# The second token chunk's first normalisation moved to GpSimd, and the last seven sums of two expert outputs moved to TensorE

**Profile.** How to read it: one execution, slowest core, us unless ns; L and a number is a source line. 1 busy time by engine, 2 the same in 40 slices (tenths; PEclk the granted TensorE clock), 3 DMA queues, 4 the chain that set the end, 5 groups by cost and what they waited for, 6 DMA issues and landing times.

```text
span 505.6 us, 14869 instructions
## 1 busy us (share of the span) xinstructions
PE 449.2 (89%) x4187; PEld 344.1 (68%) x4187; DVE 397.0 (79%) x1369; ACT 299.7 (59%) x871; POOL 354.4 (70%) x494
## 2 busy tenths in 40 slices
PE   4669999999999899989999999789999979999980
PEld 4235656676666566657566666469989979999970
DVE  7889998878978877886787788876876766565787
ACT  1245667767767766666757656547655535656640
POOL 1234678777789998988888888855777767545560
PEclk9898999999999999999999999889999979999995
DMA  8400001111112121112110011013223332222836
GB/s 305 98 21 12 23 16 53 41 54 42 41 52 59 49 65 42 59 54 60 31 30 28 23 38 34 28 46 80 75 76 75 84 109 81 78 69 67 264 123 187
DMA packets 35663, 35.04 MB, mean 69 GB/s; under 512 B 6413, under 2 KB 29424, under 8 KB 35456
## 3 DMA queue, kind: packets, MB, share of 16 engines
q1 hardware_dynamic: 28096, 20.40, 15.1%
q0 software_dynamic: 4320, 8.47, 5.0%
q10 hardware_dynamic: 3168, 5.23, 3.2%
HBM read 18.72 MB, written 11.61 MB: 60 GB/s over the span
## 4 chain that ended last, share of the span: by engine, by line
PE 55%; DVE 16%; POOL 12%; issue 9%; ACT 3%; DMA 2%; ACTq 2%; DVEq 1%; SPq 1%; POOLq 0%
PE SS L1720 10%; PE O L1731 5%; PE M L1731 5%; PE O L1577 5%; POOL expert_in L761 4%; PE PV L1532 3%; PE SX L1528 3%; PE SX L1553 3%; PE M L1631 3%; PE M L1633 3%; PE TA L1603 2%; PE O L1565 2%; POOL gg L781 2%; DVE Pm L983 2%; POOL k L703 2%
## 5 line engine op out<-in xcount | busy, mean ns | idle before, releaser
L636 ACT ACTIVATE Pm<-SS,smallt 128x128 f32<-128x128 f32 x284 | 81.4, 369 | 59.0 <-PE SS L1720 46.9
L825 POOL DMA_INDIRECT expert_out<-kp,state x71 | 73.3, 1033 | 46.8 <-DVE kp L1352 35.5
L1720 PE MATMUL SS<-zT_all 128*128 128x128 f32 x568 | 76.0, 277 | 0.0
L1720 PEld LDWEIGHTS SS<-zT_all 128*128 128x128 f32 x568 | 70.2, 195 | 0.0
L983 DVE TENSOR_TENSOR Pm<-SX,cst 128x1024 f32<-128x1024 f32 x32 | 39.1, 1222 | 12.5 <-PE SS L1553 11.7
L1577 PE MATMUL O<-Pm,vs 128*17 128x128 f32 x1024 | 48.7, 282 | 0.0
L546 ACT ACTIVATE nt<-x_all,nshift,nrs 128x128 f32<-128x128 f32 x56 | 27.3, 488 | 30.8 <-POOL nshift L723 30.8
L1577 PEld LDWEIGHTS O<-Pm,vs 128*17 128x17 f32 x1024 | 19.6, 97 | 34.3 <-issue 33.0
L703 POOL TENSOR_TENSOR k<-ex,rk 128x256 f32<-128x256 f32 x32 | 20.5, 640 | 31.3 <-DVE rk L950 29.9
L1731 PE MATMUL M<-w2T,Pm 128*128 x280 | 38.3, 281 | 3.9 <-ACT Pm L636 3.9
L1731 PE MATMUL O<-w2T,Pm 128*128 x288 | 39.3, 280 | 2.5 <-ACT Pm L636 2.0
(11 more groups left out here) (284 smaller groups left out, 1253.1 us busy)
## 6 DMA issues: line engine op xcount, KB each, us to landing
state<-expert_in SPq DMA_DIRECT2D x71, 65.0 KB, 1.9
kp<-k SPq DMA_DIRECT2D x32, 112.0 KB
x_all<-in_x_dram SPq DMA_DIRECT2D x8, 256.0 KB, 6.7
w1T<-in_W1T_dram SPq DMA_DIRECT2D x8, 256.0 KB, 3.0
w2T<-in_W2T_dram SPq DMA_DIRECT2D x8, 256.0 KB, 3.4
y_all<-expert_out ACTq DMA_DIRECT2D x4, 512.0 KB, 4.9
out_dram<-x_all SPq DMA_DIRECT2D x6, 256.0 KB
expert_out<-kp,state POOLq DMA_INDIRECT x71, 2.7
```

The lines of the kernel that those rows point to most:

```text
L636: act.activation(hT[:, u % 2, k, :], S[u % 2][:, k * P:(k + 1) * P], ACT.Gelu, bias=smallt[:, bass.ds(e * 4 + k + SM_B1, 1)]).then_inc(s[" ...
L825: pool.indirect_dma_start(Y, bass.IndirectOffsetOnAxis(ap=xt[:, t % AHEAD_ROWS, D + 1:D + 2].bitcast(I32), axis=0), ys[:, u, :], None, bou ...
L1720: ins = pe.matmul(S[u % 2][:, k * P:(k + 1) * P], w1s[:, u % 4, k * P:(k + 1) * P], xT[:, u % 4, :], start=True, stop=True)
```

**Starting point.**

| what | value |
| --- | --- |
| median of 3 runs | 507.63 us (507.29 to 508.1) |
| the profiled execution's own time | 507.53 us |
| its span in the profile | 505.6 us |
| TensorE busy | 449.2 us (89%) |
| VectorE busy | 397.0 us (79%) |
| GpSimd busy | 354.4 us (70%) |
| ScalarE busy | 299.7 us (59%) |
| mean granted TensorE clock | 0.967 |

**Reference program.**

```
mod = (silu(c) @ wmod) -> sa, ca, ga, sb, cb, gb   # per batch; |ga|, |gb| at least 0.25
h = layernorm(x) * (1 + ca) + sa
x = x + ga * attention(h)      # 16 heads, softmax over the 16 features of a head for q and k,
                               # causal, normalised by the row sum; its inputs are layernorm(h)
h = layernorm(x) * (1 + cb) + sb
x = x + gb * ffn(h)            # 8 experts, the two best of each token, weighted by a softmax of
                               # their logits; gelu(h @ W1 + b1) @ W2 + b2
```

**Patch.** GpSimd does all of the first normalisation of chunk 1 but its statistics: the scaling, in place of `first_norm(1, sq)`, the multiplication and the addition of `modulate_chunk(1, sq)`, and the second scaling, in place of `second_norm(1, sq)`. VectorE keeps the second statistics of chunk 1 and does them in step 0 of the loop, behind `masked(0, 1)`. VectorE makes silu(c) (`cR`, `cE`, `cS`, `cB`) ahead of chunk 0's statistics. At the end, for pieces 3 to 9, TensorE adds both choices by two multiplications with the identity into a PSUM bank of each piece, and VectorE multiplies the bank by the gate.

```diff
+        def late_sum(i):
+            bank = (PV, PA, S0, TA, TD, S1, M)[i - 3]
+            return bank[:, 0:(B if i < KNOWN else 2) * D].rearrange("p (b d) -> p b d", d=D)
@@ GpSimd
             first_power(1, "a_ve", "a_rs")
+            def scaled(source, r_ready, done):
+                pool.wait_ge(s[r_ready], 2)
+                for b in range(B):
+                    pool.tensor_scalar(zt[:, b, :], source[:, b, :], mv[:, 1, b, 0:1], rstd[:, 1, b:b + 1],
+                                       ALU.subtract, ALU.mult).then_inc(s[done], 1)
+            pool.wait_ge(s["a_zT"], 1)
+            scaled(x_all[:, B:2 * B, :], "a_rs", "a_y")
...
                 if n > 0 and not last:
                     affine_sums(n - 1, (b - 1) % B)
+                if n == 0:
+                    first_power(1, "a_ve2", "a_rs2")
+                    scaled(zt, "a_rs2", "a_z")
                 if n + 2 < NT:
                     keys(n + 2)
...
             keys(0)
             silu(0, 0)
-            first_power(1, "a_ve2", "a_rs2")
+            pool.wait_ge(s["a_y"], 2 * B)
+            pool.wait_ge(s["mc"], 3)
+            pool.tensor_tensor(zt[:, :, :], zt[:, :, :], mod[:, :, D:2 * D], ALU.mult).then_inc(s["a_m"], 1)
             keys(1)
+            pool.wait_ge(s["a_m"], 3)
+            pool.tensor_tensor(zt[:, :, :], zt[:, :, :], mod[:, :, 0:D], ALU.add).then_inc(s["a_m"], 1)
@@ VectorE
-            dve.wait_ge(s["x_in0"], 16)
-            layernorm_sums(0, lambda b: x_all[:, b, :], "a_st", "a_mv", "a_ve")
-
-            dve.wait_ge(s["ce"], 1)
+            dve.wait_ge(s["sigE"], 1)
             dve.tensor_scalar_add(cR[:, :], cE[:, :], 1.0).then_inc(s["cr"], 1)
...
             dve.tensor_copy(cB[:, :, :], bcast(cS[:, :], P)).then_inc(s["cr"], 1)
+            dve.wait_ge(s["x_in0"], 16)
+            layernorm_sums(0, lambda b: x_all[:, b, :], "a_st", "a_mv", "a_ve")
             first_norm(0, ya)
...
                 masked(n, 1)
+                if n == 0:
+                    dve.wait_ge(s["a_m"], 4)
+                    layernorm_sums(1, lambda b: zt[:, b, :], "a_st2", "a_mv2", "a_ve2")
                 if n + 2 < NT:
                     front1(n + 2, (b + 2) % B)
...
             front1(0, 0)
-            first_norm(1, sq)
             front2(0, 0)
             front1(1, 1)
             queries(0, 0)
-            modulate_chunk(1, sq)
...
             front3(0, 0)
             front2(1, 1)
-            second_norm(1, sq)
...
-                if part == 0:
+                if part == 0 and i >= 3:
+                    dve.wait_ge(s["o_p"], i - 2)
+                    until(dve, s["o_x"], i - 1)
+                    dve.tensor_tensor(scaled, late_sum(i), mod[:, lo:lo + n, 5 * D:], ALU.mult).then_inc(s["o_v"], 2)
+                if part == 0 and i < 3:
...
-                if part == 1:
+                if part == 1 and i < 3:
@@ TensorE, behind the expert tiles
+            def add_outputs(i):
+                c, lo, n = (i, 0, B) if i < KNOWN else (*LATE[i - KNOWN], 2)
+                for choice in range(2):
+                    ins = pe.matmul(late_sum(i), ident, output(c, choice)[:, lo:lo + n, :], start=choice == 0, stop=choice == 1)
+                ins.then_inc(s["o_p"], 1)
+
+            pe.wait_ge(s["f_h"], 4 * FT)
+            pe.wait_ge(s["f_xT"], FT)
+            for i in range(3, KNOWN):
+                pe.wait_ge(s[f"o_ld{i}"], 16)
+                add_outputs(i)
+            pe.wait_ge(s["f_yb"], FT)
+            for i in range(KNOWN, KNOWN + len(LATE)):
+                pe.wait_ge(s[f"o_ld{i}"], 16)
+                add_outputs(i)
```

More of the change, by code:

```diff
@@ L298, in build @@
         S = (S0, S1)
-        names = ("w w_k w_c w_mod w_modr w_wo x_in0 x_in1 x_in2 sigE sigR ce cr mp mc mcb mg fold bp bc1 half_ok g1 "
+        names = ("w w_k w_c w_mod w_modr w_wo x_in0 x_in1 x_in2 sigE sigR cr mp mc mcb mg fold bp bc1 half_ok g1 "
                  "a_st a_mv a_ve a_rs a_y a_m a_st2 a_mv2 a_ve2 a_rs2 a_z a_zT a_za "
@@ L307, in build @@
                  "tile meta padd "
-                 "f_xp f_xT f_ws f_m1 f_h f_m2 f_yb f_y o_v o_x "
+                 "f_xp f_xT f_ws f_m1 f_h f_m2 f_yb f_y o_v o_p o_x "
                  + " ".join(f"f_xt{u}" for u in range(AHEAD_ROWS)) + " " + " ".join(f"f_sc{u}" for u in range(RING)) + " " + " ".join(f"o_ld{c}" for c in range(KNOWN + len(LATE))))
@@ L475, in _ @@
             act.wait_ge(s["w_c"], 16)
-            act.activation(cE[:, :], cT, ACT.Exp, scale=-1.0).then_inc(s["ce"], 1)
+            act.activation(cE[:, :], cT, ACT.Exp, scale=-1.0).then_inc(s["sigE"], 1)
             act.activation(hexp[:, :], hv[:, 0, :], ACT.Exp, scale=-1.0).then_inc(s["sigE"], 1)
@@ L913, in _ @@
             modulate_chunk(0, ya)
-            dve.wait_ge(s["sigE"], 2)
+            dve.wait_ge(s["sigE"], 3)
             dve.tensor_scalar_add(sig[:, 0, :], hexp[:, :], 1.0).then_inc(s["sigR"], 1)
```

**Estimate beforehand.** The prediction took VectorE's order to bind in front of the loop and VectorE's additions of the late pieces at the end. Gains of 1.1 us at the start and 0.5 us in the tail, 1.6 us, gave 506.1 us, range 504.3 to 508.5.

**After the run.** Slower: a run takes 1.1% more time than it did.

| what | after |
| --- | --- |
| median of 4 runs | 514.21 us (511.74 to 515.73) |
| ratio to before | 1.0109, 95% interval [1.0076, 1.0143] |
| the profiled execution's own time | 515.73 us |
| its span | 513.9 us |
| VectorE busy | 392.9 us (4.1 less) |

A forecast was written before the change was run, and what follows sets the result against it.

The forecast's parts named there:

- kf of tile 0 near 27.5 once chunk 1's modulation is off VectorE: In front of the loop: kf starts near 27.5 instead of 29.43, and scores and masked(0, 1) follow about 2.5 us earlier.
- Tile 1's qw 1.1 us earlier: At the loop's start: statistics behind masked(0, 1) give 1.4 us back, so qw, at 38.37 before, comes some 1.1 us earlier.
- These 1.1 us reach the end: From tile 1's qw through the loop: the start's 1.1 us counted in full in the 1.6 us total gain.
- GpSimd has room for four scalings, 1.6 us: Before tile 0's keys GpSimd idled 3.11 us; four scalings estimated at 1.6 us from 0.62 us for 128x256.
- Moving silu(c) ahead gains nothing: In front of the loop: no gain, because the statistics that silu(c) now precedes then bind VectorE.
- The tail gains 0.5 us: After the last scatter: with sums on TensorE, the last addition ends near 502.8 instead of 503.37, 0.5 us gained.
- Strongest way to slower: the lower clock level in the tail, 510.2 us: TensorE's tail sums take 7.9 us instead of 3.5, last addition 3.7 us later; chance of slower by over 0.2%: 0.20.

The follow-up runs named there:

- the tail alone: The kernel before with only the sums of pieces 3 to 9 moved to TensorE: median 508.34 us, ratio 0.9997 [0.9965, 1.0028].
- the start alone: The whole change with the tail put back, so VectorE adds all ten pieces again: median 512.61 us, ratio 1.0084 [1.0039, 1.0128].

**Why the prediction was wrong.**

**Main cause.** The loss comes from one move in the change: chunk 1's second scaling going from VectorE to GpSimd. With that scaling alone put back on VectorE, and the rest of the change in place, the kernel took 508.41 us, 0.9993 of before [0.9957, 1.0028], against 514.21 us and 1.0109 [1.0076, 1.0143].

**How it acts, as far as shown.** Not by GpSimd's time: four unused scalings on GpSimd, 3.26 us, in the kernel with the scaling on VectorE left it at 0.9989. Not by late data alone either: with chunk 1 transposed one step later, so that TensorE no longer waited for it, the ratio was 1.0068, and with the keys of the next tile formed ahead of the scaling as well, 1.0074. What the profiles do show is a gap of 0.42 us in VectorE's issue ahead of the fifth tile's kf (its keys with the shifted keys added). kf then starts 0.24 us late, behind the start of GpSimd's gate product instead of ahead of it, and runs 0.93 instead of 0.41 us beside it. Together they put the loop 0.75 us back, in the four kernels that have the second scaling on GpSimd and nothing in its place on VectorE, and in none of the six others. Such gaps stand in every profile, the one before included, and only at places a multiple of 128 recorded VectorE instructions apart; the shorter program moved kf onto one of them. With four unread scalings and two waits, six instructions, added to VectorE's program of the whole change, in two places and two sizes, the 0.75 us were gone.

**What stays open.** The loss is 1.09 points of the ratio, some 5.5 us, and this step is 0.75 us. Whether the median follows the step is not shown. The three kernels with unread VectorE work were at 1.0035, 1.0040 and 1.0044, but their intervals reach to 1.0082, the change's own begins at 1.0076, and those of the other three kernels with the shorter program at 1.0034 and above; by the median of all its runs the kernel with full-size unread work took 511.51 us, against 507.99 before. Between the first and the last expert scatter the kernels with the scaling on GpSimd lose 1.0 to 1.7 us, the two that have the rest of the change and the scaling on VectorE 0.6 us, the tail alone none; the cause of that, and of what lies in executions that no profile shows, is open.

**What the big jumps in the profile were.** In the profiled execution after, the first two steps of the loop took 2.53 and 1.85 us more than before, where TensorE ran at the 1.2 GHz level from 38.4 to 48.8 (for 3.4 us before), and 3.8 us were lost between the loop and the experts, at that level from 338.8 to 349.2. In the profile of the start alone the low stretch there was again 3.4 us long and those two steps took 1.18 and 0.01 us more, so the long one need not come with the change. Nor need the second come with the move of the scaling: the kernel with the tail alone shows the same stretch in an execution of 512.78 us, and its ratio is 0.9997. Read alone, this one profile would have put 3.8 us on the wrong account.

Step by step:

- *kf of tile 0 near 27.5 once chunk 1's modulation is off VectorE.* Right: 27.65, from 29.43. What it waits for there, as far as the profiles tell, is the transfer that shifts the keys, whose last packet ends at 27.25, and not VectorE: with the start's part alone VectorE stood idle 1.51 us just ahead of kf, which still started at 27.66. So it cost nothing that four small `state` products ahead of it took 2.62 us beside GpSimd's work, 0.40 us before. The Trainium skill, "SBUF — State Buffer", section "Who interferes with whom", says that VectorE and GpSimd share a port pair under an exclusive lock. The stretched products, and the fifth tile's kf of 0.93 us, agree that the two engines slow each other; that one of them stood still, no row shows.
- *Tile 1's qw 1.1 us earlier.* Right in size: 0.96 us, 37.41 from 38.37.
- *These 1.1 us reach the end.* **This is the step that failed.** The prediction took the loop behind qw as a fixed length that starts earlier. With the start's part of the change alone 0.64 us of the gain was left at the second step, and then came the 0.75 us step back, which hangs on where VectorE's instructions stand and not on how much work it has. With that part alone the kernel took 512.61 us, 1.0084. Even with the second scaling back on VectorE, where the profiled loop kept 0.6 us of the lead past that place, the kernel measured 0.9993, so the gain is not to be seen in the median.
- *GpSimd has room for four scalings, 1.6 us.* Mis-sized: 3.14 and 4.00 us, from an elementwise row of 0.62 us for 128x256 that was not the same operation. The time on GpSimd in itself cost nothing, as the four unused scalings of 3.26 us show.
- *Moving silu(c) ahead gains nothing.* Not tried alone; the kernel that keeps it and has the scaling on VectorE is at 0.9993.
- *The tail gains 0.5 us.* Wrong: 10.55 us from the last scatter to the last addition, 10.56 before; the tail alone 0.9997. The sum took the late loads as landed. They land about 1 us apart, the last 8.41 us behind the last scatter (8.47 before), TensorE waits for them, and a piece's sum takes 1.03 to 1.13 us, not 0.87, with four weight loads of 0.73 us in all. Two sums were also a little off: a first bank at 499.2 and four times 0.86 us give 502.6, not 502.8, and 507.63 less 1.6 is 506.0, not 506.1.
- *Strongest way to slower: the lower clock level in the tail, 510.2 us.* It occurs, in the profile of the tail alone (1.92 us for two of the four sums, 12.10 us from the last scatter to the end), but did not in the profile after, and the ratio of the tail alone is 0.9997. The loss came from the other end of the kernel.

The Trainium skill, "Runtime: NRT & Kernel Launch", section "Instruction fetch mechanics", says that each engine's sequencer fetches the next block of its program by a DMA queue of its own while it executes, and calls the cost of crossing a block mostly hidden. That fits waits that stay at fixed places of the program whatever the time. The trace shows 0.42 us there that were not wholly hidden, with an 8 KB instruction packet starting 0.68 us behind; that the packet is VectorE's, no run shows.

**What to carry to other kernels.**

Taking instructions off an engine that binds moves every later instruction in its program, and a small wait that comes every so many instructions then falls on others; count instructions, not only microseconds, when a gap has no cause in the profile. When a change loses more than its own stretch explains, mark the same row in each step of both traces and look for the step where the difference jumps. Before charging a jump to the change, see whether a variant with an unchanged median shows it too: a stretch at the lower clock level came and went from execution to execution. And work saved behind loads that land one by one is only a longer wait.

**What the runs showed of the hardware.**

- VectorE's issue stood still 0.38 to 0.42 us, with nothing to wait for, only at places a multiple of 128 of its recorded instructions apart, in all eleven profiles; many of these places lie where it waits or works anyway.
- Four unread 128x1 scalings and two waits on VectorE, useless work, took a 0.42 us gap and a step of 0.75 us away 25 us further on; the ratio was 1.0035 [0.9999, 1.0071], against 1.0109 [1.0076, 1.0143].
- A scaling of 128x128 f32 by two per-partition scalars took 0.78 to 1.09 us on GpSimd (3.12 to 4.35 us for four), 0.28 us on VectorE (1.11 us for four). The same four took 3.12 us or 4.06 us in two kernels that differ only in the place of VectorE's unread work.
- VectorE's operations beside GpSimd's were stretched, kf from 0.41 to 0.93 us, four 128x8 products from 0.40 to 2.62 us.
- Matmuls of the same piece took 1.03 to 1.13 us at the full granted clock and 1.92 us at the lower level.
